# One pair of attention scores issued a step earlier, the fallback's flag moved behind the last adds, and v's bias loaded later

## The chip, the cores and the metric

The kernel runs on the eight cores of one Trainium2 chip. Each core has its own two of the sixteen sequences and no core waits for another. The time is that of the slowest core, in device microseconds. An engine (TensorE or PE for products, VectorE or DVE, ScalarE or ACT, GpSimd or POOL, SyncE or SP, which here issues the DMAs) runs its own instructions in its own order, and waits on semaphores for the others.

## The reference

For a batch of 16 sequences of 1024 tokens and 256 channels, with 16 heads of 16 channels:

```
xn = layernorm(x)
ct_q, ct_kv = xn @ Wd_q + b, xn @ Wd_kv + b
query = heads(ct_q @ Wu_q + b) + heads(rope(ct_q @ Wq_r + b))
key   = heads(ct_kv @ Wu_k + b) + heads(rope(xn @ Wk_r + b))
value = heads(ct_kv @ Wu_v + b)
s = softmax(query @ key.T / scale) @ value, joined, @ Wo + b
g = silu(ternary_mlp(xn))        # two layers, 256 -> 1024 -> 256, weights rounded to -1, 0, 1
out = x + s * g
```

The scores of all 16 heads, two sequences a core, are 2 x 16 x 1024 x 1024 exponentials on each core.

## The kernel before, in words

`project` computes, for four blocks of 512 tokens, the layer norm, the queries and keys with their rotation, the values, and the MLP. `attend` then runs the attention. It is built a second time (`exact`) as a fallback: at its end the first one writes a flag, `repeat`, which says whether a denominator or a query was out of range. All engines read the flag (L1437) and branch over the fallback, which is not run with these inputs.

The attention goes by `G_ALL` = 8 groups of four heads (four groups a sequence), and a group by 16 steps: 128 steps n, each with 128 keys against 512 queries of four heads. A step has, on TensorE, two pairs of score products (`score_products(n, i)`, L1758, i = 0 and 1, each a pair of 512-column products that fill two banks of PSUM), and four products that sum the probabilities times the values (`pv(n)`, L1738, the sums). On ScalarE it has two exponentials of 1024 columns (L1898), which read a pair of scores and write half a buffer of probabilities.

What sets the order is a table of semaphores. There are `RING` = 3 places for pairs of scores, so a pair waits for the exponential three before it:

```
if 2 * n + i >= RING:
    pe.wait_ge(exp_done, 2 * n + i + 1 - RING)
```

There are two buffers of probabilities, so ScalarE waits, before the first exponential of step n, for the sums of step n - 2 (`pv_done`, n - 1 of them). The sums of step n wait for both exponentials of step n. On TensorE, step n is written out as: the two pairs of scores of n, then extra work if the step has any, then the sums of n - 1, then a piece.

The extra work between scores and sums is of three kinds: sampled scores for the second sequence's shifts (L168, steps 1, 3, ... 15), four small sums of squares (L780, steps 16 to 19), and the last block of the MLP's second layer in chunks of four products (L794, every second step from 20 to 34 and from 38 to 52). The pieces behind the sums are halves of the output projection's products (`piece`, L1775): one in each step from 56 to 71 and from 103 to 118, in two of three steps from 78 to 101, and eight more from 119 on. Every eighth step the sums begin a new half of the queries, and wait until VectorE has copied the old ones out of PSUM (`evacuate`, L1921).

At the end (`finish`, `normalise_last`) the last half of the last group is divided by its denominators and projected in eight tiles. VectorE multiplies them in pairs with the gate (`gate_pair`, L1980); pairs 0, 2 and 4 are added to the residual x by GpSimd (L2112) and pair 6 by VectorE (L2062). SyncE stores the pairs in order (`store`, L1659). Between these, VectorE finds the largest denominator and query (`find_out_of_range`, L1971 to L1975), TensorE adds up over the partitions (L1863), and VectorE writes the flag (L2057).

At the start SyncE issues all loads from one queue. v's bias (`buv`, 128 KB when spread over the partitions) goes with the first half of the rotation's cosines and sines under one semaphore, `angles_loaded0`, for which VectorE waits before it first uses the angles (L1110). The bias is read at L1135.

Of the kernel before, what the change touches and what calls it, by code (L numbers as in the profile page):

```python
# [21 lines left out]
P = 128  # L22
# [6 lines left out]
NT = BT // P  # L29
# [175 lines left out]
def build_program(nc, x, pack0, pack1, pack2, buv, wo, bo, wup, wdn, cos, sin, eye16, out):  # L205
# [5 lines left out]
    with ExitStack() as ctx:  # L211
# [29 lines left out]
        with ExitStack() as part1:  # L241
# [22 lines left out]
            for name in ("wdq", "wdkv", "wuq", "wqr", "wuk"):  # L264
# [8 lines left out]
                                   (c["angles"][:, 1, halves[0]], sin[:, halves[0]]),  # L273
                                   (c["buv"], buv.partition_broadcast(P))],
# [29 lines left out]
def project(nc, sem, sb, kept_on, ctx, block, B, c, v_ones, gate, half_scale, qk_max, shared, scores, sums, sc, sources, wup, wdn, x, early,  # L304
# [190 lines left out]
    def _(sp):  # L495
# [40 lines left out]
        load_x(1)  # L536
        sp.dma_start(raw["wdn"], wdn.rearrange("(k p) d -> p k d", p=P)).then_inc(weights_loaded["wdn"], 16)
# [464 lines left out]
    def _(dve):  # L1002
# [160 lines left out]
        def first_slots(m):  # L1163
# [14 lines left out]
            if m == 0:  # L1178
                read_values(0, 0)
                lower_hidden(0, 2)  # L1180
                read_values(0, 1)

                read_xT(1, 0)
                read_xT(1, 1)
                round_weights(1, "wdn")
                lower_hidden(0, 3)
                return
# [295 lines left out]
def attend(nc, semaphore, ctx, block, sc, repeat, finished, B, x, wo, bo, eye, v_ones, gate, half_scale, qk_max, shared,  # L1483
# [46 lines left out]
    POOL_ADDS = list(range(0, TILES - 2, 2))  # L1530
# [94 lines left out]
    def _(sp):  # L1625
# [24 lines left out]
        def store(b):  # L1650

            for t in range(0, TILES, 2):
# [4 lines left out]
                else:  # L1657
                    wait(res_ready, LAST + 2)
# [52 lines left out]
    def _(pe):  # L1711
# [67 lines left out]

        def group(G):  # L1780
            b, g = G // NG, G % NG
            if exact:
                pe.wait_ge(sc.shift_loaded, 16 * sc.SHIFT_DMAS * (G + 1))
            else:
                pe.wait_ge(sc.stack_loaded[g], 16 * sc.STACK_DMAS * (b + 1))
                pe.wait_ge(sc.group_shift_loaded[g], 16 * sc.SHIFT_DMAS * (b + 1))
            for s in range(STEPS):
# [5 lines left out]
                if n or exact:  # L1793
                    for i in range(2):
                        if exact or (n, i) != (1, 0):
                            score_products(n, i)
# [68 lines left out]
        def program():  # L1865
# [7 lines left out]
            if not exact:  # L1873
                pe.wait_ge(sc.stack_loaded[0], 16 * sc.STACK_DMAS)
                pe.wait_ge(sc.group_shift_loaded[0], 16 * sc.SHIFT_DMAS)
# [28 lines left out]
    def _(dve):  # L1904
# [43 lines left out]
        def normalise_last():  # L1948
# [15 lines left out]
            nc.vector.tensor_reduce(den_max[:, B * KD * NCH:], turned, AX.X, ALU.max).then_inc(den_max_ready, 1)  # L1964
            if not exact:
                find_out_of_range()

        def find_out_of_range():

            dve.wait_ge(den_max_ready, B * KD * NCH + 1)  # L1970
# [72 lines left out]
        def program():  # L2043
# [10 lines left out]
            gate_pair(4)  # L2054
            if not exact:
                dve.wait_ge(over_total, 1)
                nc.vector.tensor_reduce(repeat[:], for_max[:, 0:2], AX.X, ALU.max  # L2057
                                        ).then_inc(finished["repeat_ready"], 1)
            t = TILES - 2
            gate_pair(t)  # L2060
            dve.wait_ge(y_free, LAST + TILES)
            nc.vector.tensor_tensor(residual_pair(t), residual_pair(t), gated_pair(t), ALU.add).then_inc(res_ready, 2)  # L2062
# [112 lines left out]
```

## Time and profile before

| what | value |
|---|---|
| median of three runs (lowest, highest) | 423.26 us (403.4, 423.76) |
| the profiled execution | 403.63 us |
| its span on the slowest core (all eight) | 401.7 us (399.6 to 401.7) |
| TensorE, products busy | 374.6 us, 93% |
| ScalarE busy | 339.6 us, 85% |
| VectorE busy | 203.9 us, 51% |
| GpSimd busy | 127.7 us, 32% |
| first exponential, last exponential ends | 138.4, 385.6 us |

Busy is the union of an engine's instructions in the profile; products are pipelined and their ends are modelled, so a busy TensorE is not one at its peak. The span runs from the core's first to its last instruction; the execution's own time also holds what lies around it. In the rows below, a line such as L1758 is a line of the kernel before; "out<-in" are its tiles, followed by partitions x elements, and x8 says that eight instructions were merged. The eight sums of a step are four products in two passes. In brackets stands the time for which the engine sat idle before the instruction, and what ended that.

### The profile page before, as it was taken

What the parts mean: (1) busy time and instruction counts of PE and PEld (TensorE: products, weight loads), DVE (VectorE), ACT (ScalarE), POOL (GpSimd) and SP (SyncE); (2) the same over time, 40 slices, a digit from 0 to 9 for tenths busy, and PEclk for the clock granted to TensorE, in tenths of its full rate; (3) what the DMA queues carried; (4) which work ended last, traced back from release to release, by engine and by line L of the source; (5) the groups of instructions that cost most, each with busy time, mean ns of one, the idle gap of its engine ahead of it and who ended that gap; (6) DMA issues with size and microseconds to landing.
All of it is one profiled execution on the core that took longest, in us unless ns stands there. A gap on an engine that the chain in (4) does not pass through costs nothing.

```text
span 401.7 us, 6574 instructions; the slowest of 8 cores (399.6 to 401.7 us)
## 1 busy us (share of the span) xinstructions
PE 374.6 (93%) x2446; PEld 143.4 (36%) x2446; DVE 203.9 (51%) x340; ACT 339.6 (85%) x426; POOL 127.7 (32%) x117
## 2 busy tenths in 40 slices
PE   8898999999999599999989998999899999999991
PEld 8544656566556111222212222222122222222340
DVE  3899988878788812200024402136622124936563
ACT  2469888688645989999999999999999999999930
POOL 5067998968645700044800001000000630000012
PEclk9999999999999879999999999999999999999998
DMA  7867314544713320033042043033035223011103
GB/s 170 226 203 184 81 52 159 103 111 154 135 28 108 108 47 7 2 56 106 2 81 52 0 77 57 0 52 83 2 54 121 64 46 111 2 33 22 28 1 113
DMA packets 24439, 30.53 MB, mean 76 GB/s; under 512 B 5104, under 2 KB 17200, under 8 KB 24400
## 3 DMA queue, kind: packets, MB, share of 16 engines
q1 hardware_dynamic: 24400, 30.04, 30.8%
q8 instruction: 21, 0.34, 0.4%
q14 instruction: 18, 0.15, 0.2%
HBM read 15.50 MB, written 10.55 MB: 65 GB/s over the span
## 4 chain that ended last, share of the span: by engine, by line
PE 74%; ACT 12%; issue 6%; DVE 4%; DMA 1%; POOL 1%; SPq 0%; ACTq 0%; POOLq 0%; DVEq 0%
PE sums L1738 28%; PE scores L600 15%; PE scores L1758 13%; ACT probs L1898 9%; PE shared L1775 6%; PE shared L664 3%; PE sums L664 3%; PE shared L794 2%; DMA x_s<-in_x 1%; PE shared L168 1%; PE scores L168 1%; DVE raw L1921 1%; PE scores L594 1%; PE scores L674 1%; ACT h_parts L938 1%
## 5 line engine op out<-in xcount | busy, mean ns | idle before, releaser
L1898 ACT ACTIVATE probs<-scores 128x1024 f32<-128x1024 f32 x256 | 241.8, 1035 | 4.2 <-PE scores L1758 1.9
L1738 PE MATMUL sums<-probs,v_ones 128*32 128x512 f32 x1024 | 137.9, 611 | 8.3 <-ACT probs L1898 6.4
L1758 PE MATMUL scores<-stack_q,stack_k 49*128 49x512 f16 x512 | 81.1, 384 | 4.8 <-DVE v_ones L1135 1.8
L1921 DVE COPY raw<-sums 128x512 f32<-128x512 f32 x16 | 11.1, 691 | 61.8 <-PE sums L1738 61.8
L1758 PEld LDWEIGHTS scores<-stack_q,stack_k 49*128 49x128 f16 x512 | 16.5, 94 | 72.6 <-ACT probs L1898 57.7
L1738 PEld LDWEIGHTS sums<-probs,v_ones 128*32 128x32 f32 x1024 | 20.6, 108 | 61.0 <-ACT probs L1898 56.2
L1993 DVE TENSOR_TENSOR gated<-shared,gate_s 128x256 f32<-128x256 f32 x28 | 11.8, 422 | 58.0 <-PE shared L1775 58.0
L917 ACT ACTIVATE scores<-scores 128x512 f32<-128x512 f32 x32 | 18.8, 588 | 26.4 <-PE scores L600 26.3
L600 PE MATMUL scores<-yT,wup_t 128*128 128x512 f16 x128 | 32.9, 379 | 1.0 <-DVE h_parts L1089 0.7
L1775 PEld LDWEIGHTS shared<-wo_s,o 128*128 128x128 f32 (+1 forms) x112 | 16.6, 187 | 47.0 <-issue 43.6
L2093 POOL TENSOR_TENSOR gated_bias<-gate_s,bo_s 128x1024 f32<-128x1024 f32 x4 | 9.5, 2370 | 74.6 <-DMA x_r<-in_x 74.3
L600 PE MATMUL scores<-xT,pack 128*128 128x512 f32 x60 | 27.9, 596 | 2.0 <-DVE xT L1078 2.0
L1943 DVE RECIPROCAL den_s<-den_s 128x256 f32<-128x256 f32 (+1 forms) x16 | 28.0, 1752 | 0.6
L1775 PE MATMUL shared<-wo_s,o 128*128 128x128 f32 (+1 forms) x112 | 27.3, 326 | 0.0
L2112 POOL TENSOR_TENSOR x_r<-x_r,probs 128x512 f32<-128x512 f32 x3 | 3.8, 1266 | 66.2 <-DVE probs L1980 66.2
L600 PE MATMUL scores<-ct,pack 128*128 128x512 f32 x48 | 24.2, 596 | 0.0
L1089 DVE TENSOR_TENSOR h_parts<-scores,h_parts 128x512 f16<-128x512 f32 x32 | 21.9, 684 | 4.2 <-ACT h_parts L938 3.6
L2079 POOL TENSOR_TENSOR gate_s<-gate_s,half_scale 128x1024 f32<-128x1024 f32 x4 | 7.5, 1893 | 44.0 <-DVE gate_s L1150 44.0
L600 PEld LDWEIGHTS scores<-yT,wup_t 128*128 128x128 f16 x128 | 12.2, 98 | 18.2 <-issue 7.9
L938 ACT CAST h_parts<-scores 128x512 f16<-128x512 f32 x32 | 18.5, 579 | 0.0
L1343 POOL TENSOR_TENSOR ms_rms<-ms_mean,halfs 128x4 f32<-128x4 f32 x4 | 4.1, 1018 | 45.3 <-DVE ms_mean L1156 45.3
L175 DVE TENSOR_REDUCE maxima<-shared 128x16 f32<-128x512 f32 x8 | 5.5, 693 | 20.1 <-PE shared L168 20.1
(159 smaller groups left out, 478.7 us busy)
## 6 DMA issues: line engine op xcount, KB each, us to landing
stack_q<-q_halves SPq DMA_DIRECT2D x48, 64.0 KB, 2.3
stack_k<-k_halves SPq DMA_DIRECT2D x48, 64.0 KB, 2.4
q_full<-rot_q SPq DMA_DIRECT2D x4, 512.0 KB, 3.9
k_full<-rot_k SPq DMA_DIRECT2D x4, 512.0 KB, 4.2
x_r<-in_x SPq DMA_DIRECT2D x4, 512.0 KB, 5.8
out<-x_r SPq DMA_DIRECT2D x8, 256.0 KB, 2.8
den_s<-raw SPq DMA_DIRECT2D x28, 64.0 KB, 2.3
o<-raw SPq DMA_DIRECT2D x28, 64.0 KB, 2.3
```

The lines of the kernel that those rows point to most:

```text
L600: last = nc.tensor.matmul(out, w, m, start=(j == 0), stop=(j == len(pairs) - 1))
L664: last = nc.tensor.matmul(out, h_parts[:, i, f, t * P:(t + 1) * P], c["wdn"][:, f], start=(f == 0 and i == 0 and t % 2 == 0), stop=(f == K ...
L917: nc.scalar.activation(h, h, ACT.Gelu).then_inc(gelu_done, 1)
L938: nc.scalar.copy(h_parts[:, 0, f], h).then_inc(hhi_ready, 1)
L1089: nc.vector.tensor_tensor(h_parts[:, 1, f], region("up", m, f), h_parts[:, 0, f], ALU.subtract).then_inc(rd["up"], 1)
L1738: last = nc.tensor.matmul(sums[32 * j:32 * j + 32], v_ones[:, b, s % KT, g * GH + j], probs[:, s % 2, j], start=(s % KT == 0), stop=(s % K ...
L1758: mm = nc.tensor.matmul(scores[:, slot(G, s, i), r], sc.stack["k"][rows, g, col, s % KT * P:(s % KT + 1) * P], sc.stack["q"][rows, g, col, ...
L1775: mm = nc.tensor.matmul(projected[:, columns], o[rows, k, t * P:(t + 1) * P], wo_s[rows, k, columns], start=True, stop=True)
L1898: nc.scalar.activation(probs[:, n % 2, 2 * i:2 * i + 2], scores[:, slot(0, n, i)], ACT.Exp, scale=SCORE_SCALE).then_inc(exp_done, 1)
L1921: nc.vector.tensor_copy(raw[:, G % 2, half * BT:(half + 1) * BT], sums[:]).then_inc(evacuated, 1)
L1943: nc.vector.reciprocal(den[rows, k, at], den[rows, k, at]).then_inc(rden_ready, 1)
L1993: nc.vector.tensor_tensor(to, projected, gate[:, b, t // NT, t % NT], ALU.mult).then_inc(y_free, 1)
```

## The change

Three things are changed. First, on TensorE, step n now issues its second pair of scores and then the first pair of step n + 1, ahead of the extra work and of the sums of n - 1; the wait for a new group's operands goes with the pair, so it comes a step earlier (`group_loaded`). Second, at the end VectorE gates pairs 2, 4 and 6 in a row and adds pairs 4 and 6 itself, GpSimd adds pairs 0 and 2 only, and the reductions for the flag come behind those adds. Third, v's bias has its own semaphore and is issued behind the next block of x; VectorE waits for it before the first values.

```
@@ -270,8 +270,8 @@
                 "angles_loaded0": [(c["angles"][:, 0, halves[0]], cos[:, halves[0]]),
-                                   (c["angles"][:, 1, halves[0]], sin[:, halves[0]]),
-                                   (c["buv"], buv.partition_broadcast(P))],
+                                   (c["angles"][:, 1, halves[0]], sin[:, halves[0]])],
+                "buv_loaded": [(c["buv"], buv.partition_broadcast(P))],
...
@@ -534,6 +534,7 @@
         load("angles_loaded0")
         load_x(1)
+        load("buv_loaded")
         sp.dma_start(raw["wdn"], wdn.rearrange("(k p) d -> p k d", p=P)).then_inc(weights_loaded["wdn"], 16)
...
@@ -1176,6 +1177,7 @@
             if m == 0:
+                dve.wait_ge(loaded["buv_loaded"], 16)
                 read_values(0, 0)
...
@@ -1527,7 +1529,7 @@
-    POOL_ADDS = list(range(0, TILES - 2, 2))
+    POOL_ADDS = [0, 2]
...
@@ -1655,7 +1657,7 @@
                 elif t in POOL_ADDS:
                     wait(pool_added, POOL_ADDS.index(t) + 1)
                 else:
-                    wait(res_ready, LAST + 2)
+                    wait(res_ready, LAST + (t - 2) // 2)
...
@@ -1777,23 +1779,30 @@
+        def group_loaded(G):
+            if G < G_ALL:
+                pe.wait_ge(sc.stack_loaded[G % NG], 16 * sc.STACK_DMAS * (G // NG + 1))
+                pe.wait_ge(sc.group_shift_loaded[G % NG], 16 * sc.SHIFT_DMAS * (G // NG + 1))
+
         def group(G):
             b, g = G // NG, G % NG
             if exact:
                 pe.wait_ge(sc.shift_loaded, 16 * sc.SHIFT_DMAS * (G + 1))
-            else:
-                pe.wait_ge(sc.stack_loaded[g], 16 * sc.STACK_DMAS * (b + 1))
-                pe.wait_ge(sc.group_shift_loaded[g], 16 * sc.SHIFT_DMAS * (b + 1))
             for s in range(STEPS):
...
-                if n or exact:
+                if exact:
                     for i in range(2):
-                        if exact or (n, i) != (1, 0):
-                            score_products(n, i)
+                        score_products(n, i)
+                elif n:
+                    score_products(n, 1)
+                    if s == STEPS - 1:
+                        group_loaded(G + 1)
+                    if n + 1 < G_ALL * STEPS:
+                        score_products(n + 1, 0)
...
@@ -1871,8 +1880,7 @@
             if not exact:
-                pe.wait_ge(sc.stack_loaded[0], 16 * sc.STACK_DMAS)
-                pe.wait_ge(sc.group_shift_loaded[0], 16 * sc.SHIFT_DMAS)
+                group_loaded(0)
                 for i in range(2):
                     score_products(0, i)
...
@@ -1961,12 +1969,11 @@
-            nc.vector.tensor_reduce(den_max[:, B * KD * NCH:], turned, AX.X, ALU.max).then_inc(den_max_ready, 1)
-            if not exact:
-                find_out_of_range()
 
         def find_out_of_range():
 
+            nc.vector.tensor_reduce(den_max[:, B * KD * NCH:], for_max[:, 0:NT * GH], AX.X, ALU.max
+                                    ).then_inc(den_max_ready, 1)
             dve.wait_ge(den_max_ready, B * KD * NCH + 1)
...
@@ -2052,14 +2059,16 @@
             normalise_last()
             gate_pair(2)
             gate_pair(4)
+            gate_pair(6)
+            for t in (4, 6):
+                dve.wait_ge(y_free, LAST + t + 2)
+                nc.vector.tensor_tensor(residual_pair(t), residual_pair(t), gated_pair(t), ALU.add
+                                        ).then_inc(res_ready, 1)
             if not exact:
+                find_out_of_range()
                 dve.wait_ge(over_total, 1)
                 nc.vector.tensor_reduce(repeat[:], for_max[:, 0:2], AX.X, ALU.max
                                         ).then_inc(finished["repeat_ready"], 1)
-            t = TILES - 2
-            gate_pair(t)
-            dve.wait_ge(y_free, LAST + TILES)
-            nc.vector.tensor_tensor(residual_pair(t), residual_pair(t), gated_pair(t), ALU.add).then_inc(res_ready, 2)
```

On TensorE, in step 1 of the attention and the one behind it. The first row is step 1's second pair of scores, whose first was issued before. A row of L1758 with a wait opens a pair, L168 are the sampled scores, L1738 the sums (four instructions, of which the first waits). Before:

```order
L1758 MATMUL scores<-stack_q,stack_k 128x512 [waits exp_done]
L1758 MATMUL scores<-stack_q,stack_k 128x512
L168 MATMUL shared<-k_diag,q_rows 128x512 [waits sampled_max_free,k_diag_ready,down_read]
L168 MATMUL shared<-k_diag,q_rows 128x512
L1738 MATMUL sums<-probs,v_ones 32x512 [waits ones_filled,exp_done,v_read,down_read]
L1738 MATMUL sums<-probs,v_ones 32x512 x3
L1758 MATMUL scores<-stack_q,stack_k 128x512 [waits exp_done]
L1758 MATMUL scores<-stack_q,stack_k 128x512
L1758 MATMUL scores<-stack_q,stack_k 128x512 [waits exp_done]
L1758 MATMUL scores<-stack_q,stack_k 128x512
L1738 MATMUL sums<-probs,v_ones 32x512 [waits exp_done]
```

In the changed kernel, from the same place (L1760 is the scores' line there, L1740 the sums'):

```order
L1760 MATMUL scores<-stack_q,stack_k 128x512 [waits exp_done]
L1760 MATMUL scores<-stack_q,stack_k 128x512
L1760 MATMUL scores<-stack_q,stack_k 128x512 [waits exp_done]
L1760 MATMUL scores<-stack_q,stack_k 128x512
L168 MATMUL shared<-k_diag,q_rows 128x512 [waits sampled_max_free,k_diag_ready,down_read]
L168 MATMUL shared<-k_diag,q_rows 128x512
L1740 MATMUL sums<-probs,v_ones 32x512 [waits ones_filled,exp_done,v_read,down_read]
L1740 MATMUL sums<-probs,v_ones 32x512 x3
L1760 MATMUL scores<-stack_q,stack_k 128x512 [waits exp_done]
L1760 MATMUL scores<-stack_q,stack_k 128x512
L1760 MATMUL scores<-stack_q,stack_k 128x512 [waits exp_done]
L1760 MATMUL scores<-stack_q,stack_k 128x512
```

A second pair, which waits for an exponential, now stands ahead of the sampled scores and of the sums of step 0; from then on each pair is one place earlier against the sums. The MLP's chunks (L794) stand in the same place as the sampled scores, ahead of the sums.

On VectorE, at the end of the kernel, from the division of the last queries on, before:

```order
L1961 TENSOR_TENSOR gated_bias<-scores,raw 128x256 x2
L1964 TENSOR_REDUCE den_max<-shared 128x1
L1971 TENSOR_REDUCE largest<-den_max 128x1
L1972 TENSOR_REDUCE largest<-qk_max 128x1
L1974 TENSOR_SCALAR over<-largest 128x1
L1975 TENSOR_SCALAR over<-largest 128x1
L1980 TENSOR_TENSOR probs<-sums,gate_s 128x512
L1980 TENSOR_TENSOR probs<-scores,gate_s 128x512
L2057 TENSOR_REDUCE repeat<-shared 128x1
L1980 TENSOR_TENSOR probs<-scores,gate_s 128x512
L2062 TENSOR_TENSOR x_r<-x_r,probs 128x512
```

and in the changed kernel:

```order
L1969 TENSOR_TENSOR gated_bias<-scores,raw 128x256 x2
L1987 TENSOR_TENSOR probs<-sums,gate_s 128x512
L1987 TENSOR_TENSOR probs<-scores,gate_s 128x512 x2
L2065 TENSOR_TENSOR x_r<-x_r,probs 128x512 x2
L1975 TENSOR_REDUCE den_max<-shared 128x1
L1978 TENSOR_REDUCE largest<-den_max 128x1
L1979 TENSOR_REDUCE largest<-qk_max 128x1
L1981 TENSOR_SCALAR over<-largest 128x1
L1982 TENSOR_SCALAR over<-largest 128x1
L2070 TENSOR_REDUCE repeat<-shared 128x1
```

The three gates and two adds now stand together, and the reductions for the flag (den_max, largest, over) behind them, with the flag last.

## Rows read from the trace of the kernel before

**Rows 1.** The page, part 5: busy us, mean ns of one | idle before, releaser.

```profile
L1898 ACT ACTIVATE probs<-scores 128x1024 f32<-128x1024 f32 x256 | 241.8, 1035 | 4.2 <-PE scores L1758 1.9
```

**Rows 2.** ScalarE's timeline, 138 to 387 us: start us, us, instruction, xcount, idle before.

```profile
138.44 3.71 ACT L1898 ACTIVATE probs<-scores 128x1024 f32<-128x1024 f32 x4
145.94 62.01 ACT L1898 ACTIVATE probs<-scores 128x1024 f32<-128x1024 f32 x66 [0.49 <-PE scores L1758]
208.56 33.87 ACT L1898 ACTIVATE probs<-scores 128x1024 f32<-128x1024 f32 x36
242.98 53.78 ACT L1898 ACTIVATE probs<-scores 128x1024 f32<-128x1024 f32 x56
296.91 88.67 ACT L1898 ACTIVATE probs<-scores 128x1024 f32<-128x1024 f32 x92
```

**Rows 3.** TensorE's timeline, 281.8 to 287.6 us: steps without extra work.

```profile
283.69 1.06 PE L1738 MATMUL sums<-probs,v_ones 128*32 128x512 f32 x8 [0.23 <-ACT probs L1898]
285.52 1.07 PE L1738 MATMUL sums<-probs,v_ones 128*32 128x512 f32 x8 [0.23 <-ACT probs L1898]
```

**Rows 4.** TensorE's timeline, 262.3 to 266.4 us: a step with half a piece.

```profile
262.50 1.06 PE L1738 MATMUL sums<-probs,v_ones 128*32 128x512 f32 x8
263.49 0.49 PE L1775 MATMUL shared<-wo_s,o 128*128 128x128 f32 x2
263.91 0.61 PE L1758 MATMUL scores<-stack_q,stack_k 49*128 49x512 f16 x4
264.47 1.06 PE L1738 MATMUL sums<-probs,v_ones 128*32 128x512 f32 x8
```

**Rows 5.** TensorE's timeline, 152.6 to 155.0 and 203.3 to 206.9 us: other extra work.

```profile
153.37 0.61 PE L168 MATMUL shared<-k_diag,q_rows 128*128 128x512 f16 x2
153.91 1.07 PE L1738 MATMUL sums<-probs,v_ones 128*32 128x512 f32 x8
...
204.05 0.61 PE L794 MATMUL shared<-wdn_t,h_parts 128*128 128x256 f16 x4
204.59 1.06 PE L1738 MATMUL sums<-probs,v_ones 128*32 128x512 f32 x8
```

**Rows 6.** The chain of waits, 277 to 284 us: start us, us, what.

```profile
279.85 1.96 ACT probs L1898 x2
...
281.85 1.06 PE sums L1738 x8
```

**Rows 7.** TensorE's timeline, 185.4 to 188.0 us: first sums of a half.

```profile
187.46 1.07 PE L1738 MATMUL sums<-probs,v_ones 128*32 128x512 f32 x8 [0.37 <-DVE raw L1921]
```

**Rows 8.** Windows: stretch, engines' busy us (xcount), granted TensorE clock, DMA share, GB/s.

```profile
138.40:145.30 6.90, 5.81 (x24) 0.77 (x24) 2.89 (x3) 5.53 (x7) 1.27 (x1) 0.51 0.26 81
```

**Rows 9.** Tile buv_s, line 1110: ns min/median/max, first and last start us.

```profile
L1135 DVE TENSOR_TENSOR v_ones<-scores,buv_s x16: 407/413/425, 33.5 to 135.4; 128x256 f32<-128x256 f32 x16
L498 SPq DMA_DIRECT2D buv_s<-in_buv x1: 595/595/595, 6.0 to 6.0; - x1
DMA to landing us min/median/max: 13.6/13.6/13.6
...
L1110 DVE SCALAR_TENSOR_TENSOR rot_q<-scores,pack,angles x2: 1273/1274/1274, 21.0 to 22.2; 128x1024 f32<-128x1024 f32 x2
```

**Rows 10.** VectorE's timeline, 390.9 to 397 us: flag and last add.

```profile
392.83 0.16 DVE L2057 TENSOR_REDUCE repeat<-shared 128x1 int32<-128x2 f32 x1
...
393.70 1.72 DVE L2062 TENSOR_TENSOR x_r<-x_r,probs 128x512 f32<-128x512 f32 x1
```

**Rows 11.** GpSimd's timeline, 389 to 397 us.

```profile
392.39 2.48 POOL L2112 TENSOR_TENSOR x_r<-x_r,probs 128x512 f32<-128x512 f32 x2 [1.00 <-DVE probs L1980]
```

**Rows 12.** Lines 1659 (last store), 1437, 211: ns min/median/max, first, last start us.

```profile
L1659 SPq DMA_DIRECT2D out<-x_r x1: 1961/1961/1961, 395.5 to 395.5; - x1
...
L1437 PEldq COMPARE_BRANCH  x1: 4733/4733/4733, 393.9 to 393.9; - x1
...
L211 SPq COMPARE_BRANCH  x1: 38/38/38, 401.3 to 401.3; - x1
```

## The prediction

> **What bounds the kernel now.** The sum is made against the profiled execution, 403.63 us with a span of 401.7 on its slowest core. The three runs shown have a median of 423.26 and a lowest of 403.4; the profiled execution lies 19.6 below that median and beside the lowest run, and the forecast is for an execution like it.
>
> I read the page first, its costliest group above all. The exponentials of the attention hold ScalarE for 241.8 us, and ScalarE is said to have sat idle before them for only 4.2 us [rows 1]. By that alone a new order of TensorE's work could win nothing. So I read ScalarE's timeline next, where the reader is to see how long each run of exponentials takes [rows 2]: 36 of them in 33.87 us is 1.88 us for a step of two, 56 in 53.78 is 1.92, 92 in 88.67 is 1.93. In a stretch in which TensorE waits for ScalarE at every step, the step takes 1.83 (283.69 to 285.52) [rows 3], 0.917 for an exponential. That is ScalarE's own pace. The 128 steps are therefore some 10 us above it, hidden in exponentials that start a little late.
>
> Why they start late stands in TensorE's timeline. A step with half a piece of the output projection [rows 4] has sums at 262.50, the piece at 263.49, two pairs of scores at 263.91 and the next sums at 264.47: 1.97 us, and no idle time is marked on any of the four rows. There TensorE is the bound: 0.99 + 0.42 + 0.56. Without the piece a step is 1.55 of TensorE's time, less than ScalarE's 1.83. The last chunk of the MLP's second layer, four products, adds 0.54 to a step (204.05 to 204.59), and the sampled scores add the same (153.37 to 153.91) [rows 5].
>
> **The new order of scores.** Nothing is added or removed here; one pair of score products of each step moves ahead of the sums of the step before, and with it its wait. Let T be the start of the second exponential of step n-1. It ends about 1.04 later, and TensorE is released 0.04 behind that (the two end at 279.85 + 1.96 = 281.81, the sums start at 281.85) [rows 6]: T + 1.08.
>
> Before, the sums come first, 0.99, then the piece if there is one, 0.42, then the first pair of step n+1, which ScalarE can read some 0.34 after its start (an estimate from the 0.56 that two pairs and the turn to the sums take [rows 4]). That is T + 2.41, or T + 2.83 with a piece; ScalarE wants it at T + 3 x 0.917 = T + 2.75. So a piece makes it late, and a step without one has 0.34 to spare. The other extra work, the MLP's chunk and the sampled scores, stands ahead of the sums and behind a pair that waits only for the earlier exponential; it runs while TensorE would have waited for ScalarE anyway.
>
> In the new order both the pair for step n+1 and the sums wait for that second exponential, and the extra work stands between them. From T + 1.08 the pair takes 0.3 with the turn to the next kind, the sums 1.06 to their end [rows 4], and ScalarE may start 0.04 later, since its two buffers of probabilities are free only when the sums of n-1 are done: T + 2.48. That is 0.27 to spare, and the piece no longer counts: the gain. But with an extra of 0.54 it is T + 3.02, 0.27 late: the loss, in every step that carries the MLP's chunk or sampled scores. The wait on ScalarE now has work queued behind it that used to fill it.
>
> The Trainium skill, "TensorE: Matmul & The Clock Gate", in "Step-by-step: what each phase is for", has it that matmuls stay in program order and that only weight loads are pulled ahead. By that rule the chunk cannot slip past the waiting scores, and the loss stands; by its opposite the first rival below would be the forecast.
>
> Stage by stage, with ScalarE's pace of 1.833 a step and the times of [rows 2] (a run of them is 0.1 longer than from start to start):
> - Steps 0 to 2, at TensorE's low clock (0.51 of full from 138.4 to 145.3) [rows 8]: one pair and one sampled pair now stand ahead of the first sums. By the loop above, at half speed, they cost 0.3; bounds -0.3 and +1.
> - Steps 3 to 35: 33 x 1.833 = 60.5. Seven steps with sampled scores and eight with the MLP's chunk, 15 x 0.27 = 4.1. Where the sums change halves, they wait for VectorE's copy of the old ones, which already cost TensorE 0.37 [rows 7]; a late step ahead of it makes the next late too, 0.15 twice. 64.9 against 61.9: **+3.0**.
> - Steps 36 to 53: 33.0 + 8 x 0.27 + 0.3 = 35.5 against 33.8: **+1.7**.
> - Steps 54 to 81: 16 steps with a piece each, TensorE's 1.96, and 12 at 1.833: 53.4, less some 0.4 by which ScalarE may now run ahead into them: 53.0 against 53.7: **-0.7**.
> - Steps 82 to 127: through 102, pieces in two of three steps; 2 x 1.96 + 1.55 = 5.47 is under 3 x 1.833 = 5.50, so those run at ScalarE's pace; then 16 of 1.96, then the tail. 16 x 1.96 + 30 x 1.833 = 86.4; the lead of 0.4 and about as much for changes of halves and the tail cancel. 86.4 against 88.6: **-2.2**.
>
> Sum of the attention: +0.3 + 3.0 + 1.7 - 0.7 - 2.2 = **+2.1**. What no row shows is how soon ScalarE starts behind sums that it waits for. I take the 0.04 of [rows 6] in the other direction; the modelled end of the products may be 0.1 off to either side, which on 24 late steps is 2.4 either way.
>
> **Bias of v.** It is issued at 6.0 and lands 13.6 later, at 19.6; VectorE's first use of the angles, which waited for it too, is at 21.0, and the bias itself is read from 33.5 on [rows 9]. SyncE's queue keeps its length; only the next x goes ahead of 128 KB. Zero, covered by 1.4 before and by over 10 after.
>
> **The end.** VectorE's add of the last pair took 1.72, since GpSimd was adding until 394.87 (392.39 + 2.48) [rows 10, 11]; only 0.55 of it lay behind that. Now GpSimd has two pairs and is through about 393.1 (it starts pair 2 some 0.6 sooner, as the flag's small reductions no longer stand ahead of its product; each add is 1.24). VectorE's two adds start near 393.5. Bounds for each are 0.55 and 1.72; I take 0.7, the lower, as GpSimd is done. So the last store is issued near 395.0 instead of 395.5, and SyncE, whose last issue held it for 1.96, gets to its end 0.5 sooner than 401.3 [rows 12].
>
> The flag was ready at 392.99 (392.83 + 0.16) [rows 10]. Now it starts behind the adds: seven small operations, about 1.2 (an estimate from the 0.16 of one and two crossings between engines): 396.1. TensorE's branch began 0.9 behind the flag and took 4.73 [rows 12]: 397.0 + 4.7 = 401.7, against SyncE's 400.8. If the branch takes less while fewer stores are moving, SyncE decides, and 0.5 is won; if not, 0.4 is lost. I take -0.1; bounds -0.5 and +0.4 with adds of 0.7.
>
> The Trainium skill, "Runtime: NRT & Kernel Launch", in "Instruction fetch mechanics", says that a taken branch out of the loaded pages must fetch its target by DMA before it goes on. By that each engine pays its fetch behind the flag, and a flag that comes last speaks against this part of the change.
>
> Forecast: 403.63 + 2.1 - 0.1 = **405.6**, 0.5% slower, which this kernel's measurement cannot tell from no change: the bound for that is 2%, 8 us.
>
> **The rivals.**
> 1. The extra work fits after all: the sums of a late step end by T + 2.75, 0.27 sooner than I have it, as if TensorE or the semaphore were quicker, or if the chunk passed the waiting pair. Then steps 3 to 53 run at ScalarE's pace, 60.8 and 33.3, and the sum is -1.1 - 0.5 - 0.7 - 2.2 = -4.5: 403.63 - 4.5 - 0.1 = 399.0. For it: rows of before have no sums that ScalarE waits for. Against: each length in the loop is a row. Chance 0.15.
> 2. The end turns against it, slower: VectorE's adds take 1.72 each as in [rows 10], the flag comes at 398.1 and TensorE's branch ends at 403.7, 2.4 behind SyncE's old 401.3. It decides as soon as the flag is later than 395.7. 405.6 + 2.4 + 0.1 = 408.1. Against it: GpSimd is done by then. Chance 0.08.
> 3. TensorE's clock: it stood at the low level for 6.9 us from 138.4, after a thin stretch [rows 8]. Three steps took 7.5 there (138.4 to 145.94) instead of 5.5. Should the thinner start hold it there once more, 2.0 are lost: 407.6. Chance 0.06.
> 4. The steps with pieces are ScalarE's after all, and the idle time between their scores and sums goes: 32 steps at 1.833 instead of 1.96, -4.1: 401.5. Against it: no idle time on [rows 4]. Chance 0.06.
>
> The forecast keeps 0.65, with a range of its own of 403.2 to 408.0 (0.1 less or more in the late steps, and the ends' bounds). The range I give reaches down toward rivals 1 and 4 and up to 2: 402.0 to 408.2. No case alone leaves 2%; together with the bounds I give 0.03 to faster than 395.6, 0.03 to slower than 411.7.
>
> **What would show it.** In the profile after, ScalarE's timeline should be broken by idle times of about 0.25 ahead of every second step from 3 to 53, ended by the sums, not by the scores; the chain should pass through sums and ScalarE there. Steps 82 to 102 should run at 1.83. Steps with a piece in each should still take 1.95. VectorE's two adds should take 0.6 to 0.7 each, and TensorE's branch should end about with SyncE's. It is wrong if the steps with the MLP's chunk keep 1.88 or fall to 1.83, or if the flag's branch lies two microseconds behind the stores.

## The result and the profile after

The changed kernel's runs took 409.24, 410.63 and 410.95 us, those of before 403.26 and 403.4: a ratio of 1.017 with an interval of 1.012 to 1.023. Executions in which the cores of a die show a lower clock are left out of every time, median and ratio here and below; the medians with them are 417.13 after and 413.33 before. The kernel is slower, and the interval reaches across the 2% that the prediction names. The forecast was 405.6 with a range up to 408.2. The direction was right; the loss was larger than forecast, and the time lies outside the range.

The profiled execution has a span of 408.8 us on its slowest core, core 7, against 401.7 before. That core's 7.1 divide into three: the first exponential 2.3 later (140.74 against 138.44), the attention 4.76 longer (251.90 against 247.14), the end 0.05 longer (16.20 against 16.15).

The 2.3 at the start are older than the attention. They stand in TensorE's timeline (start us, us, instruction, xcount, idle before), first after, then before:

```profile
14.49 3.60 PE L601 MATMUL scores<-xT,pack 128*128 128x512 f32 x4 [2.77 <-DVE xT L1079]
```

```profile
13.86 1.95 PE L600 MATMUL scores<-xT,pack 128*128 128x512 f32 x4 [1.61 <-DVE xT L1078]
```

The same four products start 0.63 later, behind a longer wait, and take 1.65 more: the granted clock of TensorE from 14.3 to 17.8 us is 0.51, its low level of 1.2 GHz, where it was 1.00 before. Together that is 2.28, and neither the order of the scores nor the end has begun by then.

The page's costliest group, part 5 (busy us, mean ns of one | idle before, releaser), answers to [rows 1]:

```profile
L1906 ACT ACTIVATE probs<-scores 128x1024 f32<-128x1024 f32 x256 | 242.4, 1035 | 8.3 <-PE sums L1740 7.1
```

ScalarE's idle time before exponentials has doubled, and what ends it has changed: the scores before, the sums now. ScalarE's timeline (start us, us, instruction, xcount, idle before) shows where, beside [rows 2]:

```profile
140.74 3.71 ACT L1906 ACTIVATE probs<-scores 128x1024 f32<-128x1024 f32 x4
146.26 1.94 ACT L1906 ACTIVATE probs<-scores 128x1024 f32<-128x1024 f32 x2 [1.82 <-PE sums L1740]
148.44 5.83 ACT L1906 ACTIVATE probs<-scores 128x1024 f32<-128x1024 f32 x6 [0.24 <-PE sums L1740]
154.55 3.77 ACT L1906 ACTIVATE probs<-scores 128x1024 f32<-128x1024 f32 x4 [0.27 <-PE sums L1740]
158.59 3.77 ACT L1906 ACTIVATE probs<-scores 128x1024 f32<-128x1024 f32 x4 [0.27 <-PE sums L1740]
162.64 3.77 ACT L1906 ACTIVATE probs<-scores 128x1024 f32<-128x1024 f32 x4 [0.27 <-PE sums L1740]
...
252.25 140.38 ACT L1906 ACTIVATE probs<-scores 128x1024 f32<-128x1024 f32 x148
```

Where one run of 66 stood, every fourth exponential now waits for the sums, and two steps take 4.045 (154.55 to 158.59) where ScalarE alone needs 3.63. From step 54 on nothing waits: 148 exponentials in 140.38, against 142.60 before (242.98 to 385.58, [rows 2]). TensorE's timeline of one late step says why:

```profile
155.89 0.39 PE L1760 MATMUL scores<-stack_q,stack_k 49*128 49x512 f16 x2
156.54 0.39 PE L1760 MATMUL scores<-stack_q,stack_k 49*128 49x512 f16 x2 [0.27 <-ACT probs L1906]
156.86 0.60 PE L168 MATMUL shared<-k_diag,q_rows 128*128 128x512 f16 x2
157.40 1.06 PE L1740 MATMUL sums<-probs,v_ones 128*32 128x512 f32 x8
158.40 0.60 PE L1760 MATMUL scores<-stack_q,stack_k 49*128 49x512 f16 x4
```

TensorE stands idle at the early pair, and the sampled scores, ready to run, come after it and ahead of the sums. The chain of waits (start us, us, what) joins the engines there:

```profile
154.55 1.95 ACT probs L1906 x2
156.50 0.04 issue
156.54 0.39 PE scores L1760 x2
156.93 0.54 PE shared L168 x2
157.47 1.04 PE sums L1740 x8
158.51 0.02 issue
158.53 0.02 ACTq L1905
158.55 0.04 issue
158.59 1.95 ACT probs L1906 x2
```

It is the loop that was forecast: exponential, pair, extra work, sums, exponential.

Stage by stage on the slowest core, from ScalarE's timeline (a run of exponentials less the 0.1 by which it is longer than from start to start; steps 54 to 81 from start to start, with the 0.15 of idle time ahead of 296.91 that the prediction's 53.7 leaves out, and steps 82 to 127 to the end of the last exponential; the forecast is the time before plus the change that was forecast):

| steps | before | forecast | after | extra work between the pairs (study 2) |
|---|---|---|---|---|
| 0 to 2 | 7.5 | 7.8 | 7.7 | 7.9 |
| 3 to 35 | 61.9 | 64.9 | 66.3 | 63.7 |
| 36 to 53 | 33.8 | 35.5 | 36.1 | 34.6 |
| 54 to 81 | 53.9 | 53.2 | 53.5 | 53.5 |
| 82 to 127 | 88.7 | 86.5 | 86.9 | 86.9 |

The cores differ in the first steps, at the low clock. The longer the low level lasts behind the first exponential (4.1 to 6.8 us on the cores of before, 4.8 to 8.1 after), the longer steps 0 to 2 take: 6.6 to 7.5 before, 7.2 to 8.4 after, in the same order of cores. Step 5 starts at 149.4 on the mean of the cores of before (148.8 to 149.8) and at 150.6 after (149.0 to 152.3).

At the end, first VectorE's timeline, then, as in [rows 12], the lines of the branch, of SyncE's end and of the stores (ns min/median/max, first, last start us):

```profile
400.45 1.28 DVE L2065 TENSOR_TENSOR x_r<-x_r,probs 128x512 f32<-128x512 f32 x2
...
402.81 0.16 DVE L2070 TENSOR_REDUCE repeat<-shared 128x1 int32<-128x2 f32 x1 [0.47 <-PE shared L1872]
```

```profile
L1439 PEldq COMPARE_BRANCH  x1: 4447/4447/4447, 404.1 to 404.1; - x1
...
L211 SPq COMPARE_BRANCH  x1: 38/38/38, 407.6 to 407.6; - x1
...
L1661 SPq DMA_DIRECT2D out<-x_r x8: 372/378/509, 339.1 to 401.8; - x8
```

The adds take 0.6 to 0.7 each, not the 1.72 of [rows 10]; the last store is issued 9.18 behind the last exponential (401.82 - 392.64) instead of 9.93; but TensorE's branch, 404.07 + 4.45 = 408.5, now ends behind SyncE.

### The profile page after: what moved, and what is told of

It is laid out like the page before. It is cut to its first block, busy times and chain, and to the rows that moved or that the text cites. A ratio compares the mean times of both kernels' runs of the same rounds, so it can differ in the third digit from the quotient of the medians.

```text
span 408.8 us, 6572 instructions; the slowest of 8 cores (405.3 to 408.8 us)
## 1 busy us (share of the span) xinstructions
PE 379.1 (93%) x2446; PEld 148.2 (36%) x2446; DVE 205.1 (50%) x341; ACT 340.3 (83%) x426; POOL 126.5 (31%) x116
## 4 chain that ended last, share of the span: by engine, by line
PE 51%; ACT 34%; issue 7%; DVE 4%; DMA 1%; POOL 1%; SPq 0%; ACTq 0%; POOLq 0%; DVEq 0%
ACT probs L1906 31%; PE sums L1740 15%; PE scores L601 15%; PE scores L1760 7%; PE shared L665 3%; PE sums L665 3%; PE shared L795 2%; PE shared L1777 2%; DMA x_s<-in_x 1%; PE shared L168 1%; DVE raw L1929 1%; PE scores L168 1%; PE scores L595 1%; PE scores L675 1%; ACT h_parts L939 1%
## 5 line engine op out<-in xcount | busy, mean ns | idle before, releaser
L1740 PE MATMUL sums<-probs,v_ones 128*32 128x512 f32 x1024 | 137.4, 609 | 2.7 <-DVE raw L1929 2.1
L1760 PE MATMUL scores<-stack_q,stack_k 49*128 49x512 f16 x512 | 86.9, 386 | 12.1 <-ACT probs L1906 8.5
L1760 PEld LDWEIGHTS scores<-stack_q,stack_k 49*128 49x128 f16 x512 | 21.2, 93 | 91.0 <-ACT probs L1906 77.4
L1740 PEld LDWEIGHTS sums<-probs,v_ones 128*32 128x32 f32 x1024 | 20.6, 108 | 47.4 <-issue 40.8
L601 PE MATMUL scores<-xT,pack 128*128 128x512 f32 x60 | 29.6, 626 | 3.2 <-DVE xT L1079 3.2
L2121 POOL TENSOR_TENSOR x_r<-x_r,probs 128x512 f32<-128x512 f32 x2 | 2.5, 1268 | 63.3 <-DVE probs L1987 63.3
L601 PEld LDWEIGHTS scores<-yT,wup_t 128*128 128x128 f16 x128 | 12.2, 98 | 18.2 <-issue 7.9
```

Source lines behind the costliest of these rows:

```text
L601: last = nc.tensor.matmul(out, w, m, start=(j == 0), stop=(j == len(pairs) - 1))
L1740: last = nc.tensor.matmul(sums[32 * j:32 * j + 32], v_ones[:, b, s % KT, g * GH + j], probs[:, s % 2, j], start=(s % KT == 0), stop=(s % K ...
L1760: mm = nc.tensor.matmul(scores[:, slot(G, s, i), r], sc.stack["k"][rows, g, col, s % KT * P:(s % KT + 1) * P], sc.stack["q"][rows, g, col, ...
```

## The experiments

The theory was that the order of scores makes the whole loss, by the sums that stand behind a waiting pair and extra work. Its rivals: the end, v's bias (the first exponential was late on core 7), scores rather than sums, or TensorE short of time wherever the work stands. Times are medians, and ratios are to runs of the kernel before on the same chip. "Steps 5 to 53" is from the start of step 5's first exponential to that of step 54.

**1. The parts alone.** The order alone, the end alone, the bias alone, each put into the kernel before as in the diff ahead.

> The kernel before with the new order of scores alone; the end and v's bias as before. Theory A: the loss is the order's, and sits in the steps with sampled scores or an MLP chunk, each about 0.39 us longer than ScalarE's pace. Then the attention, from the first exponential to the end of the last, is 251.7 to 252.4 us (before 246.0 to 247.2), the steps 5 to 53 take 99.9 (before 93.1), and the run is near 408.0. Rival B: the order costs the 2.1 that was forecast, and the rest came with v's bias or the end: attention near 249, run near 405.5.

Measured: 409.13 (409.02 to 409.25), 1.013 (1.008 to 1.018); attention 251.8 to 252.5 on the eight cores; steps 5 to 53 99.9.

> The kernel before with the new end alone. Theory A, from the two traces: from the last exponential to the end of the span 15.9 to 16.3 us on every core, against 14.8 to 16.5 before (mean 15.65), as TensorE's branch, 4.2 to 4.7 us behind the flag, now ends last; the run 0 to 0.8 slower, 403.3 to 404.1. Rival: the end is as long as before, and no difference over 0.2 is seen.

Measured: 403.70, 1.000 (0.998 to 1.002); from the last exponential to the end 15.9 to 16.3, mean 16.1.

> The kernel before with v's bias loaded behind the next x and waited for on its own. Theory A: nothing, the first exponential starts at 137.9 to 139.2 us on the eight cores as before, the run within 0.4 of before. Rival C: the first exponential, which came at 140.7 on the slowest core of the changed kernel and at 138.4 on that of the kernel before, is late because of this edit: 139.5 to 140.7 on some cores and the run 1 to 2 us slower.

Measured: 403.92, 1.000 (0.998 to 1.002); the first exponential at 138.1 to 139.7.

The order alone has a ratio of 1.013, the whole change 1.017, and their intervals overlap: the order is the loss, as far as these runs can tell. It costs 6.8 in steps 5 to 53, gives back 2.2 behind them, and costs 1.1 ahead of them: with the order alone step 5 starts at 150.4 on the mean of the cores, against 149.4 before. The end has a mean over the cores of 16.1, 0.46 above the profiled execution of before, but other executions with the old end have means of 15.9 (order alone, bias alone) and 16.1 (the third buffer in the old order, study 4), so that even this small loss is not shown to be the edit's. The bias costs nothing that its interval could show.

When the first exponential comes differs from execution to execution and core to core (137.5 to 140.7). In all traces together it came at 139.3 or later, up to 140.7, on 14 cores. Twelve of them had a stretch at the low clock before 40 us, as core 7 above, and no other core had one. Why the clock fell on these cores is open: 12 of the 14 are among the 72 cores with the bias loaded late, 2 among the 40 with the bias as before, and those two are in the best version below. The load may make such cores more frequent, which these runs do not settle.

**2. Extra work between the two pairs.** In the changed kernel the early pair moves behind the extra work, still ahead of the sums:

```
                 elif n:
                     score_products(n, 1)
-                    if s == STEPS - 1:
-                        group_loaded(G + 1)
-                    if n + 1 < G_ALL * STEPS:
-                        score_products(n + 1, 0)
...  (sampled scores, sums of squares, MLP chunk)
+                if not exact and n:  # the same four lines here
                 if n:
                     pv(n - 1)
```

> The changed kernel, but a step issues its second pair, then the extra work, and only then the first pair of the next step and the sums; so the extra work runs in the time in which TensorE waits for ScalarE. Theory A: the late steps fall from 2.23 to 1.83, steps 5 to 53 take 92 to 93 us instead of 99.9, steps 54 to 126 stay at 53.5 and 85.0, and the run is near 402, 7 below the changed kernel. Rival B, that a pair ahead of the sums makes any step with extra work too long for TensorE, wherever the work stands: steps 5 to 53 stay above 98.

Measured: 404.76, 1.003 (1.001 to 1.006); steps 5 to 53 95.8, the later ones as expected. Some 60% of the loss went, not all of it. TensorE's timeline of this kernel:

```profile
154.89 1.07 PE L1740 MATMUL sums<-probs,v_ones 128*32 128x512 f32 x8
155.89 0.61 PE L1760 MATMUL scores<-stack_q,stack_k 49*128 49x512 f16 x4
156.42 1.06 PE L1740 MATMUL sums<-probs,v_ones 128*32 128x512 f32 x8
157.42 0.39 PE L1760 MATMUL scores<-stack_q,stack_k 49*128 49x512 f16 x2
157.74 0.61 PE L168 MATMUL shared<-k_diag,q_rows 128*128 128x512 f16 x2
158.28 0.39 PE L1760 MATMUL scores<-stack_q,stack_k 49*128 49x512 f16 x2
158.60 1.06 PE L1740 MATMUL sums<-probs,v_ones 128*32 128x512 f32 x8
```

No idle time is marked, and two steps take 3.71 (154.89 to 158.60), more than ScalarE's 3.63. My expectation had not counted that a pair alone between other kinds costs more: 0.32 each (157.42 to 157.74, 158.28 to 158.60) where two together cost 0.53 (155.89 to 156.42), 0.11 for the split.

**3. Extra work behind the sums**, where the pieces stand, with the early pair ahead as in the changed kernel:

```
...
+                if n:
+                    pv(n - 1)
...  (sampled scores, sums of squares, MLP chunk)
-                if n:
-                    pv(n - 1)
```

> The changed kernel with two buffers, but the extra work (sampled scores, sums of squares, MLP chunks) stands behind the sums of its step, where the pieces stand, instead of between the waiting pair and the sums. Theory A: what made the steps late is that the extra work stood ahead of the sums that ScalarE waits for; behind them the sums start 0.38 us after the exponential, not 0.91, and TensorE changes its kind of product five times in two steps, not six as with the extra work between the two pairs (3.72 us a pair of steps there): 2.08 + 1.54 = 3.62 for two steps, under ScalarE's 3.63. Steps 5 to 53 take 92 to 93.5 us, the run is near 401.5. Rival B: with two buffers TensorE has no slack for 0.54 in a step wherever it stands: steps 5 to 53 stay above 95.5, as with the extra work between the pairs.

Measured: 403.22, 0.999 (0.997 to 1.000); steps 5 to 53 93.1. In TensorE's timeline the two steps take 3.61 (160.00 to 163.61):

```profile
160.00 1.06 PE L1740 MATMUL sums<-probs,v_ones 128*32 128x512 f32 x8 [0.23 <-DVE raw L1929]
161.00 0.61 PE L168 MATMUL shared<-k_diag,q_rows 128*128 128x512 f16 x2
161.54 0.61 PE L1760 MATMUL scores<-stack_q,stack_k 49*128 49x512 f16 x4
162.07 1.07 PE L1740 MATMUL sums<-probs,v_ones 128*32 128x512 f32 x8
163.07 0.60 PE L1760 MATMUL scores<-stack_q,stack_k 49*128 49x512 f16 x4
163.61 1.07 PE L1740 MATMUL sums<-probs,v_ones 128*32 128x512 f32 x8
```

Same work, same two buffers, other place: the loss in steps 5 to 53 is gone. The run missed its 401.5: the slowest core's first exponential came at 140.2, and step 5 starts at 150.2 on the mean of the cores, which the expectation left out.

**4. A third buffer of probabilities**, in the changed kernel and, as a control, in the kernel before:

```
-    probs = sb("probs", [P, 2, GH, BT])
+    probs = sb("probs", [P, 3, GH, BT])
...
-                    if i == 0 and n >= 2:
-                        act.wait_ge(pv_done, n - 1)
+                    if i == 0 and n >= 3:
+                        act.wait_ge(pv_done, n - 2)
```

> The changed kernel with a third buffer of probabilities, so that an exponential waits for the sums of three steps before instead of two. Theory A: the late steps come from ScalarE's wait for the sums that stand behind pair and extra work; with one more buffer that wait is gone, and TensorE's own time for two such steps (2.08 + 1.54) is just below ScalarE's 3.66. Then steps 5 to 53 fall from 99.9 to 91 to 93 us and the run is near 401. Rival B: ScalarE waits for scores that come late, which a buffer doesn't mend: steps 5 to 53 stay above 98 and the run near 409.

Measured: 399.63, 0.992 (0.989 to 0.995); steps 5 to 53 92.2, 54 to 81 52.6. From 147.59 to the second of its two gates (L912) ScalarE's timeline has no marked wait left:

```profile
147.59 60.62 ACT L1906 ACTIVATE probs<-scores 128x1024 f32<-128x1024 f32 x65 [0.64 <-PE scores L1760]
...
208.81 33.40 ACT L1906 ACTIVATE probs<-scores 128x1024 f32<-128x1024 f32 x36
```

> The kernel before with a third buffer of probabilities and nothing else. Theory A: the old order was held up in its steps with pieces by scores behind the piece, not by the buffers: steps 54 to 126 stay near 140.7. What the buffer mends is the first step of a half, where the sums wait for VectorE's copy, some 0.15 each: steps 5 to 53 fall from 93.1 to 91.5 to 92.5, and the run by 1 to 2, to 401.5 to 402.5. Rival: the buffer was what held the steps with pieces: steps 54 to 126 fall below 138.

Measured: 403.56, 1.002 (0.999 to 1.004). Every stage is that of before to 0.02:

```profile
208.11 33.88 ACT L1898 ACTIVATE probs<-scores 128x1024 f32<-128x1024 f32 x36
241.82 0.88 ACT L911 ACTIVATE gate_s<-shared,half_scale 128x256 f32<-128x256 f32 x2
242.53 53.79 ACT L1898 ACTIVATE probs<-scores 128x1024 f32<-128x1024 f32 x56
296.47 88.68 ACT L1898 ACTIVATE probs<-scores 128x1024 f32<-128x1024 f32 x92 [0.15 <-PE scores L1758]
```

Here I was wrong: I had given the buffer 1 to 2 us at the changes of halves. In the old order the next step's scores stand behind the sums, so that ScalarE waits for them and never for the buffer. With the early pair it is the other way round. In steps 5 to 53 the buffer and the order are worth something only together (92.2; either alone 93.1 or 99.9). That settles that ScalarE waited for the sums, and not for scores.

**5. The new order from step 54 on only**, the old one before that.

```
                 elif n:
+                    if n < 54:
...  (the wait for a new group's operands)
+                        if n > 1:
+                            score_products(n, 0)
                     score_products(n, 1)
...
-                    if n + 1 < G_ALL * STEPS:
+                    if n >= 53 and n + 1 < G_ALL * STEPS:
                         score_products(n + 1, 0)
```

> The changed kernel, but with the old order of scores in steps 0 to 53 and the new one from 54 on, where the extra work is pieces only. Theory A: both parts keep their own price: steps 5 to 53 93.1 us as before, steps 54 to 81 53.5 and 82 to 126 85.0 as in the changed kernel; attention 243.8 to 245, run near 401.3, 2.2 below the kernel before. Rival: the gain of the later steps depends on ScalarE coming into them late, and goes when it is on time: steps 54 to 126 back above 140.

Measured: 401.51, 0.995 (0.993 to 0.997); steps 5 to 53 93.1, 54 to 81 53.5, 82 to 126 85.0. The parts add.

**6. Toward a version that beats both.** Study 5's order with the third buffer, and the pieces spread. In the table of pieces stand the first step and the pace, where 2 is a half piece in each step and 3 is one in two of three steps:

```
-    FIRST_PIECE = {(b, 0): ((b * NG + 3) * STEPS + 8, 2) ...
+    FIRST_PIECE = {(b, 0): ((b * NG + 3) * STEPS + 8, 3) ...
-    FIRST_PIECE |= {(b, 1): ((b + 1) * NG * STEPS + 14, 3) ...
+    FIRST_PIECE |= {(b, 1): ((b + 1) * NG * STEPS + 16, 3) ...
```

> The order of the run with the new order from step 54 on, a third buffer of probabilities, and the first 16 half pieces in two of three steps instead of each step (the next 16 two steps later). Theory A: TensorE's time is then below ScalarE's in all but 16 steps with pieces: steps 5 to 53 91 to 92.5 us, steps 54 to 126 134 to 136, run 396 to 398. Rival B: with both engines near their pace each late step stays late, and the run is no better than 400.

Measured: 399.49, 0.990 (0.988 to 0.993); steps 5 to 53 93.1, not the 91 to 92.5 expected, for the reason of the control: in the old order the buffer does nothing. Steps 54 to 126 136.0.

> The changed kernel with the third buffer and the slower pace of the first 32 half pieces (two in three steps, the second 16 two steps later). Theory A: the gains add: steps 5 to 53 92.2 us as with the third buffer, 54 to 81 51.2 as in the run with the slower pace (52.6 without it), 82 to 126 84.4 to 84.8; run 398.3, 1.2% below the kernel before. Rival B: the steps with the slower pace are no faster once ScalarE comes into them without delay: 54 to 81 52.5, run 399.6.

Measured: 398.68 (398.05 to 399.76), 0.988 (0.985 to 0.991); on cores 2 to 7 of its profile steps 5 to 53 92.2, 54 to 81 51.2, 82 to 126 84.8.

> As the kernel with third buffer and slower pace, but the reductions for the flag and the flag itself stand where they stood before the change; VectorE still adds the last two pairs. Theory A: the end goes by TensorE's branch, 5.5 us behind a flag that comes last, and by SyncE's, 3.0 to 3.9 behind its last issue; with the flag early TensorE is done before, and SyncE comes 0.4 sooner than in the kernel before: 15.0 to 15.6 us from the last exponential to the end on the mean of the cores, against 16.1 with the flag last and 15.65 before. Run near 397.7. Rival B: the last issue is longer while the other engines branch (1.96 against 0.37), which eats the gain: 15.6 to 16.4.

Measured: two runs, 397.72 and 397.89, too few for an interval. From the last exponential to the end 14.2 to 15.7, mean 14.75, better than expected and 1.4 less than with the flag last (mean 16.17 in the run ahead). Rows of the lines of the branch and the stores on core 2:

```profile
L1439 PEldq COMPARE_BRANCH  x1: 3887/3887/3887, 388.9 to 388.9; - x1
...
L1439 SPq COMPARE_BRANCH  x1: 55/55/55, 392.6 to 392.6; - x1
...
L1661 SPq DMA_DIRECT2D out<-x_r x8: 372/392/1839, 327.6 to 389.9; - x8
```

TensorE's branch ends at 392.7, 12.2 behind the last exponential (380.54) and not 15.9 as in the changed kernel; SyncE comes to its own at 392.6, and this core's span ends at 395.8. The last issue is long again, 1.84 here and 0.5 to 2.3 on the others, as the rival had it, but that costs less than a flag that comes last.

> The version put together: the new order of scores, a third buffer of probabilities, the slower pace of the first 32 half pieces, VectorE's adds of the last two pairs with the flag where it stood before, and v's bias loaded as before the change. Theory A: all parts keep the price they had apart, and v's bias none: steps 5 to 53 92.2 us, 54 to 81 51.2, 82 to 126 84.8, the end 14.8 on the mean of the cores; run 397.8, a ratio of 0.986 to the kernel before. Rival: bringing v's bias back costs 1 or more at the start: 399 or above.

Measured: 397.92 (396.65 to 398.7), 0.985 (0.982 to 0.988). The best version is 1.5% faster than the kernel before and some 12 us faster than the changed one. ScalarE's timeline from step 54 on, where before took 142.60:

```profile
243.87 137.90 ACT L1904 ACTIVATE probs<-scores 128x1024 f32<-128x1024 f32 x148
```

## Why the prediction was right and wrong

- **The bound and the direction**: right. ScalarE is held by TensorE; the pieces stop counting where two of three steps have one, and the extra work starts to. The Trainium skill says in "TensorE: Matmul & The Clock Gate", "Step-by-step: what each phase is for", that matmuls stay in program order. This trace agrees: the sampled scores waited behind the pair that was idle for 0.27 (156.54).
- **The late step, the step that failed**: the mechanism was right, its size was not. I had 0.27 late for each of 23 steps; in the step shown it was 0.40. Let T be the start of the second exponential, 154.55 + 0.92 = 155.47. The sums start at 157.40, T + 1.93, forecast T + 1.92: right. ScalarE starts at 158.59, T + 3.12, forecast T + 3.02: it starts 1.19 behind the start of the sums, not 1.10. I took 0.04 from the other direction, exponential to TensorE, and it is 0.13 behind the modelled end (157.40 + 1.06), of which the chain puts 0.08 behind the end that it shows (158.51). And ScalarE would start at T + 2.72, not T + 2.75, as its pace is 0.907 (1.81 to 1.82 a step where nothing waits), not the 0.917 of [rows 3].
- **What that makes in steps 3 to 53**: 17 of the 23 steps take 2.22 to 2.31, 0.34 to 0.47 more than the same steps before, 6.6 of the 6.8 that steps 5 to 53 lose. The other six (3, 20, 26, 34, 42 and 50) take 2.06 to 2.09 and did so before; the forecast charged them as well. Against ScalarE's pace the 23 steps take 8.7 more, where I had 6.2, and the other steps 1.1 more, where I had 0.6; the faster pace gives back 0.9. That is the 2.0 by which these steps came out above the forecast.
- **The bound of that term**: I had named it as what no row shows, and given 0.1 to either side, 2.4 in all (on 24 steps, though the sum has 23). That alone put the end of the forecast's own range at 408.0; the bounds of the start and the end were not added to it. What went past it is the sum of several terms of one sign: on the slowest core steps 3 to 53 2.0 more than forecast, the stages behind them 0.7, the end 0.15, and a first exponential 2.3 later, less 0.1 in steps 0 to 2, 5.1 in all against 408.8 - 403.7 in the span. The first exponential had no term and no bound at all, although the eight cores of before spread over 1.2. The late start is not needed to leave the range: with the order alone it came at 137.7 to 139.0, and the run still took 409.13.
- **Steps 0 to 2**: I had 0.3 with bounds of -0.3 and +1. The slowest core shows 0.2 (7.5 to 7.7), the mean of the cores 0.8 (7.0 to 7.8); four cores with a longer low clock, in the next point, make most of it.
- **The clock**, rival 3, came true in part, and I had given it 0.06. On the slowest core the low level lasted as long as before: a window over the 6.9 us behind the first exponential shows a granted clock of 0.51, as [rows 8] did. But on cores 0, 2, 3 and 6 it lasted 10.2 us, where it lasted 6.8 on all eight cores of before, and steps 0 to 2 took 7.9 to 8.4 there, against 6.7 to 7.5. In all traces together it lasted 10.2 on 33 of 64 cores that start the attention in the new order and on 5 of 48 in the old one. Core 7, which sets the time of the profiled execution, lost 1.65 to the low clock much earlier, at 14.5 us.
- **Steps 54 to 127**: -0.5 and -1.8 against -0.7 and -2.2, right in mechanism. Steps with a piece each kept 1.95, so rival 4 fell; rival 1 fell with the late steps.
- **The end**: within its bounds, +0.05 for -0.1. Against the last exponential the last store was forecast at 9.4 and came at 9.2, TensorE's end at 16.1 and came at 15.9. Rival 2's adds of 1.72 did not come. TensorE's branch took 4.45 (3.89 with the flag early), and in that time the profile has one packet of the instruction queue q8 in flight. The Trainium skill says in "Runtime: NRT & Kernel Launch", "Instruction fetch mechanics", that a taken branch out of the loaded pages waits for a fetch by DMA. TensorE's rows agree with that; GpSimd's next instruction came 0.4 behind its branch (404.0 to 404.4), so that it did not pay as the prediction had it for each engine.
- **v's bias**: no cost in the time, as forecast, within the interval of 0.998 to 1.002.

## What to carry to other kernels

When an instruction that waits is moved ahead of others on an in-order engine, list what now stands between its wait and the next thing that another engine needs; work that used to fill the wait becomes its price. Before such a move, ask which resource the waiting engine will run into next: here the early scores moved the wait from scores to a buffer, and one more buffer turned a loss of 1.7% into a gain of 0.8%, though the same buffer in the old order was worth nothing that its interval could show. A stage that a change does not touch still needs a bound, from its spread over cores and executions: the first exponential here. A release is priced in the direction in which it goes, from its own row or with a bound wide enough for all steps that share it, since a tenth of a microsecond counts once for every late step.

## What the runs showed of the hardware

- ScalarE started 1.19 behind the start of four sums with a modelled duration of 1.06; TensorE started 0.04 behind the end of an exponential (156.50 to 156.54).
- A pair of score products alone between other kinds of products takes 0.32 to the next kind; two together take 0.53.
- The last store's issue on SyncE took 0.37 on all cores with the flag last. Where the other engines branched meanwhile it took 1.96 [rows 12], and 0.37 to 2.3 on the cores of the last two runs of study 6.
- TensorE's granted clock stood at 0.5 for 6.8 or 10.2 us around the first exponential, on every core of every trace, and on 12 cores once more before 40 us, where the first exponential came at 139.3 or later.
